# Mixture-of-experts stages written out tile by tile, with the three products one tile further apart

### What is the reference?

```python
x = x + 0.5 * ffn(layernorm(x))      # experts, stage 0
x = x + attn(layernorm(x))           # 16 heads, causal, 8 sequences of 256
x = x + 0.5 * ffn(layernorm(x))      # experts, stage 1 (same weights)

def ffn(x, w_gate, b_gate, W1, b1, W2, b2):    # 2048 tokens, D=128, 8 experts, hidden 512
    probs = softmax(x @ w_gate + b_gate)
    e, p = argmax(probs), max(probs)           # one expert for each token
    h = relu(x @ W1[e] + b1[e])
    return (h @ W2[e] + b2[e]) * p
```

### What does the change do?

Three rings get another depth (`WRING` 4, `xsT` and `hT` three buffers in place of two). A step is turn t+3, hidden t+2, output t. The hidden layer of a tile goes into one of four banks, one tile to a bank, where before it took two banks and there were two pairs. All four ReLUs of an even tile are ScalarE's, those of an odd tile VectorE's. The loops over tiles are gone: all 23 tiles are written out, and the tile's expert is read from a fixed address. GpSimd's code is the same. The edits in the file (the former `step` functions and loops are cut here):

```diff
-WRING = 3
+WRING = 4
+XRING = 3
-        xsT = sb("xsT", [P, 2, P])
-        hT = sb("hT", [P, 2, HC, P])
+        xsT = sb("xsT", [P, XRING, P])
+        hT = sb("hT", [P, XRING, HC, P])
+        def relu_done(eng, f, t):
+            if t % 2 == 0:
+                eng.wait_ge(e_ha[f], t // 2 + 1)
+            elif t > 0:
+                eng.wait_ge(e_hd[f], t // 2 + 1)
 # ScalarE
-                    need(act, e_y[f], t - 1)
-                    for c in range(2):
-                        mm = act.activation(hT[:, par, c, :], bank[2 + 2 * par][:, c * P:(c + 1) * P], ACT.Relu,
+                    need(act, e_y[f], t - XRING + 1)
+                    for c in range(HC):
+                        mm = act.activation(hT[:, t % XRING, c, :], bank[2 + t % 4][:, c * P:(c + 1) * P], ACT.Relu,
-                with act.Fori(1, NS // RING) as i:
-                    for k in range(RING):
-                        step(RING * i + k, k)
+                for t in range(-3, NS):
+                    if 0 <= t + 3 < NS:
+                        copy_T(t + 3)
+                    if 0 <= t + 2 < NS and t % 2 == 0:
+                        relu(t + 2)
 # VectorE
+                for t in range(3):
+                    weights(t)
+                for t in range(-2, NS):
+                    if 0 <= t + 2 < NS and t % 2 == 1:
+                        relu(t + 2)
+                    if t >= 0:
+                        out_copy(t)
+                        if t + 3 < NS:
+                            weights(t + 3)
 # TensorE
-                    need(pe, e_ha[f], t - 1)
-                    need(pe, e_hd[f], t - 1)
+                    if t >= 4:
+                        relu_done(pe, f, t - 4)
-                        mm = pe.matmul(bank[2 + 2 * (k % 2) + c // 2][:, (c % 2) * P:(c % 2 + 1) * P],
+                        mm = pe.matmul(bank[2 + t % 4][:, c * P:(c + 1) * P],
-                with pe.Fori(1, NS // RING) as i:
-                    for k in range(RING):
-                        step(RING * i + k, i, k)
+                for t in range(-3, NS):
+                    if 0 <= t + 3 < NS:
+                        turn(t + 3)
+                    if 0 <= t + 2 < NS:
+                        hidden(t + 2)
+                    if t >= 0:
+                        output(t)
```

More of the change, by code:

```diff
@@ L237, in build @@
         e_h = sems("hidden_product", 2)
-        e_ha = sems("hidden_relu_act", 2)
-        e_hd = sems("hidden_relu_dve", 2)
+        e_ha = sems("hidden_relu_even", 2)
+        e_hd = sems("hidden_relu_odd", 2)
         e_y = sems("out_product", 2)
@@ L557, in expert_tiles, with copy_T, relu @@
             def expert_tiles(f):
-                def copy_T(t, par):
+                def copy_T(t):
                     act.wait_ge(e_T[f], t + 1)
-                    need(act, e_h[f], t - 1)
-                    act.copy(xsT[:, par, :], bank[par][:, 0:P]).then_inc(e_Tc[f], 1)
-                def relu(t, par, k):
+                    need(act, e_h[f], t - XRING + 1)
+                    act.copy(xsT[:, t % XRING, :], bank[t % 2][:, 0:P]).then_inc(e_Tc[f], 1)
+                def relu(t):
                     act.wait_ge(e_h[f], t + 1)
-                    need(act, e_y[f], t - 1)
-                    for c in range(2):
-                        mm = act.activation(hT[:, par, c, :], bank[2 + 2 * par][:, c * P:(c + 1) * P], ACT.Relu,
-                                            bias=ew[:, k, HID + c:HID + c + 1])
+                    need(act, e_y[f], t - XRING + 1)
+                    for c in range(HC):
+                        mm = act.activation(hT[:, t % XRING, c, :], bank[2 + t % 4][:, c * P:(c + 1) * P], ACT.Relu,
+                                            bias=ew[:, t % WRING, HID + c:HID + c + 1])
                     mm.then_inc(e_ha[f], 1)
[L571 to L578, removed]
-                for k in range(RING):
-                    step(k, k)
-                with act.Fori(1, NS // RING) as i:
-                    for k in range(RING):
-                        step(RING * i + k, k)
-                for t in range(NS // RING * RING, NS):
-                    step(t, t % RING, do_T=t + 2 < NS, do_h=t + 1 < NS)
+                for t in range(-3, NS):
[3 more added lines that the diff above has]
+                        relu(t + 2)
             for q in range(NQ):
@@ L815, in expert_tiles, with relu @@
             def expert_tiles(f):
-                def relu(t, par, k):
+                def relu(t):
                     dve.wait_ge(e_h[f], t + 1)
[L818 to L821, removed]
+                    need(dve, e_y[f], t - XRING + 1)
+                    for c in range(HC):
+                        i1 = dve.tensor_scalar(hT[:, t % XRING, c, :], bank[2 + t % 4][:, c * P:(c + 1) * P],
+                                               ew[:, t % WRING, HID + c:HID + c + 1], 0.0,
@@ L822, in relu, with weights @@
                                                ALU.add, ALU.max)
                     i1.then_inc(e_hd[f], 1)
-                def weights(t, k):
-                    e = dve.value_load(te[0:1, bass.ds(t, 1)], min_val=0, max_val=NE - 1)
+                def weights(t):
+                    e = dve.value_load(te[0:1, t:t + 1], min_val=0, max_val=NE - 1)
                     need(dve, e_yc[f], t - WRING + 1)
-                    dve.tensor_scalar(ew[:, k, :], experts[:, bass.ds(e, 1), 0:WCOLS].rearrange("p a c -> p (a c)"),
+                    dve.tensor_scalar(ew[:, t % WRING, :],
+                                      experts[:, bass.ds(e, 1), 0:WCOLS].rearrange("p a c -> p (a c)"),
@@ L832, in weights, with out_copy @@
                                       1.0, None, ALU.mult).then_inc(e_w[f], 1)
-                def out_copy(t, i, k):
+                def out_copy(t):
                     dve.wait_ge(e_y[f], t + 1)
[L837 to L846, removed]
+                    need(dve, e_st[f][t % OUT], 16 * (t // OUT))
+                    dve.tensor_tensor(ys_sb[:, t % OUT, :], bank[6 + t % 2][:, 0:D],
+                                      ew[:, t % WRING, HID + HC:WCOLS], ALU.add).then_inc(e_yc[f], 1)
@@ L847, in expert_tiles @@
                 dve.wait_ge(r_te[f], 1)
                 dve.wait_ge(e_all, 16 * NE)
[L849 to L855, removed]
-                        step(RING * i + k, i, k)
-                for t in range(NS // RING * RING, NS):
-                    step(t, NS // RING, t % RING, do_w=t + WRING < NS, do_h=t + 1 < NS)
+                for t in range(3):
+                    weights(t)
@@ L1042, in expert_tiles, with turn, hidden, output @@
             def expert_tiles(f):
-                def turn(t, i, k):
-                    pe.wait_ge(e_xs[f][k], 16 * (i + 1))
+                def turn(t):
+                    pe.wait_ge(e_xs[f][t % RING], 16 * (t // RING + 1))
                     need(pe, e_Tc[f], t - 1)
-                    pe.transpose(bank[k % 2][:, 0:P], xs_sb[:, k, :], ident).then_inc(e_T[f], 1)
-                def hidden(t, i, k):
+                    pe.transpose(bank[t % 2][:, 0:P], xs_sb[:, t % RING, :], ident).then_inc(e_T[f], 1)
+                def hidden(t):
                     pe.wait_ge(e_Tc[f], t + 1)
                     pe.wait_ge(e_w[f], t + 1)
-                    need(pe, e_ha[f], t - 1)
-                    need(pe, e_hd[f], t - 1)
+                    if t >= 4:
+                        relu_done(pe, f, t - 4)
                     for c in range(HC):
-                        mm = pe.matmul(bank[2 + 2 * (k % 2) + c // 2][:, (c % 2) * P:(c % 2 + 1) * P],
-                                       ew[:, k % WRING, c * P:(c + 1) * P], xsT[:, k % 2, :], start=True, stop=True)
+                        mm = pe.matmul(bank[2 + t % 4][:, c * P:(c + 1) * P],
+                                       ew[:, t % WRING, c * P:(c + 1) * P], xsT[:, t % XRING, :],
+                                       start=True, stop=True, **MM_BANK)
                     mm.then_inc(e_h[f], 1)
[L1059 to L1062, removed]
+                def output(t):
+                    e = pe.value_load(te[0:1, t:t + 1], min_val=0, max_val=NE - 1)
+                    relu_done(pe, f, t)
                     need(pe, e_yc[f], t - 1)
@@ L1065, in output @@
                         w2 = experts[:, bass.ds(e, 1), WCOLS + c * D:WCOLS + (c + 1) * D]
-                        mm = pe.matmul(bank[6 + k % 2][:, 0:D], hT[:, k % 2, c, :],
+                        mm = pe.matmul(bank[6 + t % 2][:, 0:D], hT[:, t % XRING, c, :],
                                        w2.rearrange("p a c -> p (a c)"), start=(c == 0), stop=(c == HC - 1))
                     mm.then_inc(e_y[f], 1)
[L1070 to L1080, removed]
-                with pe.Fori(1, NS // RING) as i:
[L1082 to L1085, removed]
+                for t in range(-3, NS):
[5 more added lines that the diff above has]
+                        output(t)
             pe.wait_ge(cb_s, 1)
```

### What does the profiler show before the change?

The page is one execution under the profiler, slowest core; times in us unless marked ns, Lnnn a source line. Parts: engine busy times, 40 slices in busy tenths (PEclk is TensorE's granted clock), DMA queues, the critical chain, the costliest instruction groups (busy, mean ns, idle before and its releaser), DMA issues.

```text
span 379.4 us, 7642 instructions
## 1 busy us (share of the span) xinstructions
PE 266.3 (70%) x2114; PEld 196.0 (52%) x2115; DVE 213.3 (56%) x609; ACT 145.4 (38%) x325; POOL 196.5 (52%) x357
## 2 busy tenths in 40 slices
PE   0821987698706557699999999998851388686960
PEld 0821976597703333345555555553640277585960
DVE  3467343444535887466677667667549334434534
ACT  1563222222302651156665666767320032222220
POOL 2305665666423221267777777767412656565650
PEclk9999998969975995589999999999875598989895
DMA  7950111112140247644221211200200111112117
GB/s 230 416 172 13 44 45 48 42 37 43 39 125 1 69 143 224 210 148 130 63 71 46 66 60 55 70 5 1 85 28 0 35 44 41 44 42 41 35 43 221
DMA packets 34203, 31.06 MB, mean 82 GB/s; under 512 B 3265, under 2 KB 28226, under 8 KB 34178
## 3 DMA queue, kind: packets, MB, share of 16 engines
q1 hardware_dynamic: 31234, 24.72, 20.7%
q0 software_dynamic: 2944, 6.04, 6.1%
HBM read 18.09 MB, written 12.45 MB: 81 GB/s over the span
## 4 chain that ended last, share of the span: by engine, by line
PE 57%; DVE 12%; DMA 7%; issue 6%; SPq 6%; POOL 5%; another core or an unknown queue 4%; ACT 3%; ACTq 0%; POOLq 0%; DVEq 0%
PE bank L1066 12%; PE bank L1055 12%; PE bank L1166 4%; PE bank L1192 4%; PE bank L1142 3%; SPq L350 3%; PE bank L1189 3%; PE bank L1047 3%; PE bank L1022 2%; PE bank L1208 2%; PE bank L1172 2%; DVE hot_lane L794 2%; DVE x L863 2%; DMA xs_sb<-xn_d,tok_g 2%
## 5 line engine op out<-in xcount | busy, mean ns | idle before, releaser
L643 ACT ACTIVATE pT<-bank 128x512 f32<-128x512 f32 x96 | 57.4, 599 | 43.6 <-PE bank L1166 22.6
L439 POOL DMA_INDIRECT y_d<-ys_sb,tok_s x46 | 47.2, 1026 | 39.0 <-DVE ys_sb L838 32.3
L1066 PE MATMUL bank<-experts,hT 128*128 x368 | 56.5, 302 | 15.2 <-ACT hT L567 10.2
L1055 PE MATMUL bank<-xsT,ew 128*128 128x128 f32 x368 | 56.4, 303 | 9.6 <-ACT xsT L561 7.9
L1066 PEld LDWEIGHTS bank<-experts,hT 128*128 128x128 f32 x368 | 50.6, 213 | 17.6 <-issue 17.4
L1055 PEld LDWEIGHTS bank<-xsT,ew 128*128 128x128 f32 x368 | 52.0, 218 | 11.9 <-ACT xsT L561 9.1
L433 POOL DMA_INDIRECT xs_sb<-xn_d,tok_g x46 | 45.1, 980 | 20.3 <-issue 12.5
L909 DVE TENSOR_REDUCE mh<-bank 128x2 f32<-128x512 f32 x64 | 44.0, 689 | 16.5 <-PE bank L1142 16.4
L567 ACT ACTIVATE hT<-bank,ew 128x128 f32<-128x128 f32 x92 | 28.9, 367 | 57.5 <-PE bank L1055 25.0
L820 DVE TENSOR_SCALAR hT<-bank,ew 128x128 f32<-128x128 f32 x92 | 27.9, 344 | 33.3 <-remote 15.2
L503 POOL TENSOR_SCALAR_AFFINE_SELECT pT<-pT 128x512 f32<-128x512 f32 x64 | 40.7, 636 | 0.0
(11 more groups left out here) (125 smaller groups left out, 428.1 us busy)
## 6 DMA issues: line engine op xcount, KB each, us to landing
sp_d<-spl SPq DMA_DIRECT2D x32, 192.0 KB, 2.9
experts<-in_experts SPq DMA_DIRECT2D x8, 578.0 KB, 8.9
qz<-sp_d SPq DMA_DIRECT2D x32, 96.0 KB
ks<-sp_d SPq DMA_DIRECT2D x32, 96.0 KB
xn_d<-xn SPq DMA_DIRECT2D x8, 256.0 KB, 4.7
yg<-y_d SPq DMA_DIRECT2D x8, 256.0 KB, 3.4
x<-in_x SPq DMA_DIRECT2D x4, 256.0 KB, 4.6
out<-x SPq DMA_DIRECT2D x4, 256.0 KB, 2.3
```

Of the source, the lines that this page charges most:

```text
L439: pool.indirect_dma_start(y_d[:, :], bass.IndirectOffsetOnAxis(ap=tok_s[:, t:t + 1], axis=0), ys_sb[:, t % OUT, :], None).then_inc(e_st[f] ...
L643: act.activation(pT[:, u, :], bank[2 + u % 2][:, :], ACT.Exp, scale=SCALE).then_inc(a_e, 1)
L1055: mm = pe.matmul(bank[2 + 2 * (k % 2) + c // 2][:, (c % 2) * P:(c % 2 + 1) * P], ew[:, k % WRING, c * P:(c + 1) * P], xsT[:, k % 2, :], st ...
L1066: mm = pe.matmul(bank[6 + k % 2][:, 0:D], hT[:, k % 2, c, :], w2.rearrange("p a c -> p (a c)"), start=(c == 0), stop=(c == HC - 1))
```

### What were the times without the change?

| | before |
|---|---|
| median of three runs | 382.81 us |
| the profiled execution | 381.18 us, span 379.4 us |
| TensorE busy | 266.3 us (70%) |
| GpSimd busy | 196.5 us (52%) |
| VectorE busy | 213.3 us (56%) |
| ScalarE busy | 145.4 us (38%) |
| expert stage 0, first gather to last scatter's issue | 34.30 to 105.72 us |
| expert stage 1, first gather to last scatter's issue | 296.06 to 367.38 us |

### What was predicted before the run?

GpSimd's issues, 2.56 us a tile, were taken as the floor of the expert stages. Of 22 us lost in waits, 3 us for the later start and 6 us for pauses left came off: 13 us gained, 370 us, range 362 to 379 us.

### Did it help?

The kernel now needs 6.3% more time.

The kernel became slower: 407.03 us (median of 9 runs, 404.05 to 409.32) against 382.76 us (median of 10), a ratio of 1.0635 with a 95% interval of 1.0598 to 1.0672. Ratios are taken over the fast runs alone and can differ by up to 0.4% from that of the two medians, and the profiled execution after is one of the slow ones, 3.5 us above its median. It took 410.5 us, with a span of 408.8 us; the span grew by 29.4 us, where the medians differ by 24.3 us. Most of that is in the two expert stages: stage 0 now runs from 33.94 to 116.14 us (first gather to last scatter's issue), 82.2 us against 71.4 us, and stage 1 from 310.03 to 396.60 us, 86.6 us against 71.3 us. That is 26.0 us of the 29.4 us.

A forecast was written before the change was run, and what follows sets the result against it.

The forecast's parts named there:

- what remains is better covered, as one more tile stands ready between the products.: Expert stages: waits left after writing out are better hidden by one more ready tile; no separate size given.
- Written out, most of them should go.: Expert stages: most pauses, read as code loading around the loops, vanish when written out; 6 us allowed for pauses left.
- the forecast gain of 13 us: Both expert stages: 22 us of lost waits, less 3 us for the later start and 6 us for pauses left.
- the some 22 us of waits: GpSimd's scatter waits in both expert stages: 25.1 us lost, less about 3 us for the unavoidable first tiles.
- GpSimd's 2.56 us a tile as the floor of a stage.: Expert stages: gather 0.97 us, scatter 0.99 us and 0.30 us before each bound a stage; TensorE needs 1.9 us.
- stay off the path: Expert stages: a tile's ReLUs take twice as long on one engine but have a tile's time more, adding nothing.
- The later first output, put at 1 to 1.5 us a stage.: Start of each expert stage: first output comes behind one more turn and hidden product; 3 us taken off the gain.
- The way to the other side, TensorE at the half clock over most of both stages.: Expert stages: TensorE at about 3.6 us a tile, pauses kept, about 390 us; chance 0.09 for slower by over 0.2%.

### Why was the prediction wrong?

**The main cause of the outcome is a dependency that the prediction did not follow: the weight copy.** The hidden product was moved one tile further ahead, and the copy of its weights, which VectorE makes behind an output copy, stayed at three tiles ahead. So the hidden product of tile t+2 waited for weights copied behind output t-1, the product just before it. In the trace after, the weight copy ends at 62.59 us and the hidden product starts to load those weights at 62.65 us, in the next tile 66.07 and 66.14 us; in the first expert stage a tile takes 3.45 us on average where it took 3.08 us before. With the weights copied four tiles ahead, and nothing else undone, the kernel took 386.03 us against 384.94 us for the kernel before (ratio 1.0002). With the weights copied two tiles ahead in the kernel before, which makes the same order there, it took 417.35 us (ratio 1.0841). Undoing it removes the loss and doing it alone makes the loss.

**"what remains is better covered, as one more tile stands ready between the products."** This is the step that failed: the waits grew instead, from 32.3 us in 24 before a scatter to 66.5 us in 44. The change enlarged three rings, one of them the weights' from three buffers to four, but a ring gives a lead only if its producer is told to run further ahead. The fourth weight buffer was never filled early. The prediction followed the ReLUs into the new order and not the weights, though the hidden product waits for both in the same function.

**"Written out, most of them should go."** This step, on the pauses of up to 4.3 us in the expert stages, also failed, and the forecast gain of 13 us rested on it. The pauses were read as code being loaded around the loops, and no row showed code being loaded: in such a pause of the kernel before, inside the loop (71.1 to 75.3 us), all 112 DMA packets were gathers and scatters. The kernel before with its loops written out and nothing else took 384.17 us against 384.94 us (ratio 0.9992), with a pause of 4.29 us still in stage 0. The pauses are absent from stage 0 of the changed kernel, whose longest wait of a scatter behind its first one was 2.6 us, but come back once the weights are copied early: the copy of a transposed tile then waited until 59.80 us for a transpose that ended at 55.83 us by the records. So even the repaired change gains nothing, and the some 22 us of waits that the prediction drew on were not to be had this way.

**What makes these pauses stays open.** The loops were written out in the kernel before (ratio 0.9992). With the weights copied early, the pace of TensorE (one gather less ahead: 1.008), the register loads (left out: 0.9833) and the amount of TensorE's work (half of the output product left out: 0.9914) were changed one by one, and pauses of some 4 us stayed in each. Leaving out register loads or products did shorten the scatters' waits, to 25.2 us and 28.8 us against 35.3 us, so they may bear on how often a pause comes. In one pause the trace shows a signal that came later than the work was done: ScalarE went on with a transpose at 59.80 us and with the hidden product that TensorE makes behind it, 1.06 us long by its record, at 59.97 us.

**GpSimd's 2.56 us a tile as the floor of a stage.** Right as a sum of two issues, but no run reached it over a stage (the nearest, without the choice of the expert, took 2.9 to 3.0 us a tile from the first to the eighteenth scatter), so it was no estimate of what a stage would take.

**The ReLUs of a tile on one engine "stay off the path".** This held as far as the time shows: with them on one engine and the weights copied early, it was that of the kernel before (ratio 1.0002). Four ReLUs took 1.14 us where two on each engine took 0.62 us. They stand on the chain in a few tiles, so a cost below the noise isn't ruled out.

**The later first output, put at 1 to 1.5 us a stage.** It was smaller: the first scatter is issued 44.72 - 33.94 = 10.8 us behind the first gather in stage 0, against 10.7 us before, and 11.4 us against 10.5 us in stage 1.

**The way to the other side, TensorE at the half clock over most of both stages.** It was not what happened. The kernel after had a mean granted clock of 1.00 (the 2.4 GHz level) from 44 to 100 us and of 0.94 from 325 to 385 us, above the 0.91 of the kernel before in such stretches. The side was right, at chances of 0.09, and its mechanism wasn't.

### What carries over to other kernels?

When a consumer is moved a tile ahead, list every semaphore that it waits for and move each producer's lead with it; a deeper ring whose producer keeps its old index gives nothing. In a regular step, look for the gap that the chain calls "issue" and that comes in every tile: compare its end with the ends of all the instructions that the consumer waits for, and not only with the releaser that is named. And a pause read as belonging to a loop is cheap to test, by writing the loop out alone, before a larger change is built on it.

### What did the runs show of the hardware?

Signals of TensorE's finished products can reach the waiting engines some 4 us after the records' ends, and then several at once. With the weights copied early, a hidden product ended at 54.83 us and a transpose at 55.83 us by their records, and VectorE and ScalarE went on at 58.97 and 59.80 us; the ReLU of the product made behind that transpose, 1.06 us long by its record, started at 59.97 us, so the transpose had been done before its signal came. In such a pause of the kernel before (71.1 to 75.3 us) all 112 DMA packets were gathers and scatters, with no instruction packet among them; in this one of the repaired kernel 126 of 127 were. The kernel after, which waits in every tile, shows none of it in stage 0: with 3.45 us a tile and a mean granted clock of 1.00 from 44 to 100 us, no wait from 44 to 110 us was longer than 3.2 us.
